# Eight adaLN blocks on one core: the task lists of all engines in a new order

**Profiler page.** How to read it: one execution, slowest core, us unless ns; L and a number is a source line. 1 busy time by engine, 2 the same in 40 slices (tenths; PEclk the granted TensorE clock), 3 DMA queues, 4 the chain that set the end, 5 groups by cost and what they waited for, 6 DMA issues and landing times.

```text
span 481.6 us, 9329 instructions
## 1 busy us (share of the span) xinstructions
PE 439.4 (91%) x3023; PEld 238.0 (49%) x3026; DVE 389.3 (81%) x1462; ACT 268.3 (56%) x571; POOL 254.9 (53%) x345
## 2 busy tenths in 40 slices
PE   3476959998999999999999999999999999999997
PEld 2222424354555554564475456544566446554655
DVE  6675847797988999888997998899989998994366
ACT  2212525684565755576566756475757565777321
POOL 5344722556167645886457556763487336434612
PEclk9855885997999999999999999999999999999999
DMA  3694370224251454224515235144244335103000
GB/s 95 177 218 103 82 177 21 87 55 108 51 160 53 108 139 137 62 49 117 180 52 136 76 95 139 52 106 109 92 128 118 75 86 136 46 3 90 1 24 22
DMA packets 40944, 45.32 MB, mean 94 GB/s; under 512 B 9448, under 2 KB 32520, under 8 KB 40896
## 3 DMA queue, kind: packets, MB, share of 16 engines
q1 hardware_dynamic: 35652, 40.92, 32.8%
q10 hardware_dynamic: 5244, 3.82, 3.1%
HBM read 33.70 MB, written 10.61 MB: 92 GB/s over the span
## 4 chain that ended last, share of the span: by engine, by line
PE 68%; DVE 12%; DMA 10%; SPq 4%; ACT 2%; issue 2%; POOL 1%; ACTq 0%; DVEq 0%
PE s_bank L1304 13%; PE s_bank L1288 12%; PE pv_bank L1323 10%; DMA q_stack<-max_rows 9%; PE gate_bank L1403 7%; PE up_bank L1418 7%; PE gate_bank L1444 5%; PE misc L1235 4%; DVE s_bank L1087 3%; DVE x_n L1044 2%; SPq L539 2%; PE misc L1267 2%; PE up_bank L1348 2%; PE misc L1377 1%; DVE stats_x L1034 1%
## 5 line engine op out<-in xcount | busy, mean ns | idle before, releaser
L1087 DVE CUSTOM_DVE_ANT_0 s_bank<-s_bank,causal_row 128x256 f32<-128x256 f32 (+3 forms) x512 | 239.7, 515 | 48.9 <-PE s_bank L1288 46.7
L906 ACT ACTIVATE probs<-s_bank 128x512 f32<-128x512 f32 x320 | 179.8, 597 | 83.1 <-PE s_bank L1304 81.6
L1304 PE MATMUL s_bank<-q_stack,k_stack 75*128 75x128 bf16 (+3 forms) x512 | 117.7, 312 | 17.3 <-DMA q_stack<-max_rows 16.4
L1288 PE MATMUL s_bank<-k_stack,q_stack 72*128 72x256 bf16 (+3 forms) x512 | 125.9, 317 | 4.8 <-DMA q_stack<-q_scr 2.6
L766 POOL TENSOR_SCALAR_AFFINE_SELECT probs<-probs 128x512 f32<-128x512 f32 (+1 forms) x96 | 76.1, 796 | 95.5 <-ACT probs L906 95.2
L1323 PE MATMUL pv_bank<-probs,v_aug 128*32 128x512 f32 (+3 forms) x1024 | 87.7, 447 | 0.2
L1304 PEld LDWEIGHTS s_bank<-q_stack,k_stack 75*128 75x128 bf16 x512 | 46.3, 100 | 81.2 <-ACT probs L906 25.1
L1288 PEld LDWEIGHTS s_bank<-k_stack,q_stack 72*128 72x128 bf16 x512 | 46.5, 102 | 67.3 <-DVE row_max L1087 38.9
L1087 DVE DVE_READ_ACCUMULATOR2_ANT row_max<- 128x1 f32 x512 | 72.3, 141 | 0.0
L1323 PEld LDWEIGHTS pv_bank<-probs,v_aug 128*32 128x32 f32 x1024 | 24.0, 109 | 35.7 <-issue 26.6
L1403 PE MATMUL gate_bank<-h2T,wg 128*128 128x512 f32 x76 | 40.8, 619 | 0.2 <-ACT h2T L927 0.2
(11 more groups left out here) (180 smaller groups left out, 500.9 us busy)
## 6 DMA issues: line engine op xcount, KB each, us to landing
k_stack<-k_scr SPq DMA_DIRECT2D x96, 96.0 KB
q_stack<-q_scr SPq DMA_DIRECT2D x93, 96.0 KB
coef_all<-coef_scr SPq DMA_DIRECT2D x28, 256.0 KB, 3.7
k_scr<-k_parts SPq DMA_DIRECT2D x32, 96.0 KB, 1.9
q_scr<-q_parts SPq DMA_DIRECT2D x31, 96.0 KB, 1.9
k_scr<-k_parts SPq DMA_DIRECT2D x32, 64.0 KB, 1.8
x_res<-in_L_attn_x SPq DMA_DIRECT2D x8, 256.0 KB, 3.8
x_in<-in_L_attn_x ACTq DMA_DIRECT2D x7, 256.0 KB, 4.0
```

The source lines that it names most:

```text
L906: nc.scalar.activation(dst, src, ACT.Exp, scale=SCALE).then_inc(exp_done, 1)
L1087: final = nc.vector.tensor_tensor_reduce(out=scores, in0=scores, in1=causal_row[:, T - w:T], scale=1.0, scalar=MASKED, op0=ALU.add, op1=AL ...
L1288: final = nc.tensor.matmul(dst[:, w * i:w * (i + 1)], q_stack[0:KROWS, h, P * qt:P * (qt + 1)], k_stack[0:KROWS, h, 0:w], start=(i == 0), ...
L1304: final = nc.tensor.matmul(dst[:, at:at + w], k_stack[0:MROWS, hh, P * j:P * (j + 1)], q_stack[0:MROWS, hh, P * j:T], start=True, stop=True)
```

**Starting point.**

| | before |
|---|---|
| median of three, lowest and highest | 481.72 us, 480.62 to 481.82 |
| the profiled execution's time | 483.31 us |
| its span | 481.6 us |
| TensorE (PE) busy | 439.4 us, 91% |
| VectorE (DVE) busy | 389.3 us, 81% |
| ScalarE (ACT), GpSimd (POOL) busy | 268.3 us, 254.9 us |
| bytes moved | 45.32 MB |

**Task.**

```python
mod = (silu(c) @ wmod).reshape(8, 6, 1, 128)         # sa, ca, ga, sb, cb, gb of each sequence
h = layernorm(x) * (1 + ca) + sa
q, k, v = heads(h @ Wq + bq), heads(h @ Wk + bk), heads(h @ Wv + bv)
att = softmax(where(causal, q @ k.T / sqrt(8), -inf))          # x: (8, 512, 128), 16 heads
x = x + ga * (layernorm((att @ v) @ Wo + bo) * gamma + beta)
h = layernorm(x) * (1 + cb) + sb
coef = top2(softmax(h @ router))                                # 8 experts, hidden width 64
x = x + gb * (sum_e coef_e * ((silu(h @ gate_e) * (h @ up_e)) @ down_e)
              + (silu(h @ sh_gate) * (h @ sh_up)) @ sh_down)
```

**Change tried.** Only the lists in `ORDER` change; every task does what it did. In the first turn TensorE's q and k of the next sequence move ahead (q behind s1.0.2, k behind s1.0.5), `centre1` moves back, and `max.0` by two units. On SP `stack` goes ahead of `max.1` in the first turn and in turns 1 and 3, and `load.2`, `max.2`, `load.3` move from one side of `xres` to the other in several turns. On ScalarE one `mods` is left at the start and seven stand between the exponentials. The lists of all turns differ in the places of many single units.

```diff
@@ -83,208 +83,206 @@
 
 ORDER = {
     "head": {
-        "pe": ("cond gates xt k q v"),
-        "dve": ("xs cond cols xn gates k q"),
-        "act": ("xt k q stack gates"),
-        "pool": ("xs late"),
+        "pe": ("cond xt gates k v q"),
+        "dve": ("xs cond xn cols gates k q"),
+        "act": ("xt k gates q stack"),
+        "pool": ("xs"),
         "sp": ("stack"),
     },
     "first": {
-        "pe": ("centre1 s1.0.0 s1.0.1 xt s1.0.2 s1.0.3 q s1.0.4 s1.0.5 s1.0.6 s1.0.7 s1.0.8 s1.0.9 s1.0.10 s1.1.0 "
-                 "s1.1.1 max.0 s1.1.2 s1.1.3 k s1.1.4 s1.1.5 s2.1.0 s2.1.1 s1.1.6 s1.1.7 s2.1.2 s1.1.8 s2.1.3 s1.1.9 "
-                 "s2.1.4 v s1.1.10 s2.1.5 s2.1.6 s1.2.0 s2.1.7 s1.2.1 s2.1.8 s1.2.2 max.1 s2.1.9 s1.2.3 pv.1.0 s1.2.4 "
-                 "pv.2.1 s1.2.5 s2.2.0 s1.2.6 s2.2.1 s1.2.7 s2.2.2 s1.2.8 pv.2.2 s1.2.9 s2.2.3 s2.2.4 s1.2.10 pv.2.3 "
-                 "s1.3.0 s2.2.5 s2.2.6 s1.3.1 s2.2.7 s1.3.2 max.2 s2.2.8 s1.3.3 pv.2.0 s1.3.4 s1.3.5 pv.3.1 s1.3.6 "
-                 "s2.2.9 s1.3.7 s2.3.0"),
-        "dve": ("xs centre0 centre1 s1.0.0 s1.0.1 s1.0.2 s1.0.3 s1.0.4 s1.0.5 s1.0.6 q s1.0.7 s1.0.8 s1.0.9 s1.0.10 "
-                 "s1.1.0 s1.1.1 s1.1.2 s1.1.3 s1.1.4 s1.1.5 s1.1.6 s1.1.7 k s1.1.8 s1.1.9 s1.1.10 s1.2.0 s1.2.1 s1.2.2"),
-        "act": ("mods0 mods1 mods2 xt mods3 mods4"),
-        "pool": ("xs xn pick0 pick1 msplit.0 pick2 q k msplit.1 s2.1.3 s2.1.7 s2.1.9"),
-        "sp": ("load.0 load.1 max.0 max.1 stack"),
+        "pe": ("xt s1.0.0 s1.0.1 s1.0.2 q s1.0.3 s1.0.4 s1.0.5 k s1.0.6 s1.0.7 s1.0.8 s1.0.9 s1.0.10 s1.1.0 s1.1.1 "
+                 "s1.1.2 centre1 s1.1.3 max.0 s1.1.4 s1.1.5 v s1.1.6 s1.1.7 s2.1.0 s2.1.1 s2.1.2 s2.1.3 s1.1.8 s1.1.9 "
+                 "s2.1.4 s2.1.5 s1.1.10 s2.1.6 s2.1.7 s1.2.0 s1.2.1 s2.1.8 s1.2.2 s1.2.3 max.1 pv.1.0 s2.1.9 s1.2.4 "
+                 "pv.2.1 pv.2.2 s1.2.5 s1.2.6 s2.2.0 s1.2.7 s2.2.1 s1.2.8 s2.2.2 s1.2.9 s2.2.3 s1.2.10 s2.2.4 s1.3.0 "
+                 "s2.2.5 s2.2.6 s1.3.1 s1.3.2 s2.2.7 max.2 pv.2.3 s2.2.8 s1.3.3 s2.2.9 s1.3.4 pv.2.0 s1.3.5 s1.3.6 "
+                 "s2.3.0 pv.3.1 s1.3.7 s2.3.1 s1.3.8 s2.3.2"),
+        "dve": ("xs s1.0.0 s1.0.1 s1.0.2 centre0 s1.0.3 s1.0.4 q s1.0.5 s1.0.6 s1.0.7 s1.0.8 s1.0.9 s1.0.10 s1.1.0 k "
+                 "s1.1.1 s1.1.2 s1.1.3 s1.1.4 s1.1.5 centre1 s1.1.6 s1.1.7 s1.1.8 s1.1.9 s1.1.10 s1.2.0 s1.2.1 s1.2.2"),
+        "act": ("xt mods0 q k max.0 -v s2.1.0 s2.1.1 s2.1.2 s2.1.3 s2.1.4 s2.1.5 mods1 s2.1.6"),
+        "pool": ("xs xn -late q pick0 msplit.0 k s2.1.3 msplit.1 s2.1.7 pick1"),
+        "sp": ("load.0 load.1 max.0 stack max.1"),
     },
     "turn1": {
-        "act": ("xin --v -q -mods5 -max.0 -k -s2.1.0 -s2.1.1 -s2.1.2 -s2.1.3 -s2.1.4 -mods6 -v -s2.1.5 -s2.1.6 "
-                 "-s2.1.7 -max.1 -s2.1.8 -s2.1.9 -s2.2.0 -s2.2.1 -s2.2.2 -s2.2.3 -s2.2.4 -s2.2.5 -s2.2.6 -s2.2.7 "
-                 "-max.2 -s2.2.8"),
-        "pool": ("xs xn -msplit.2 -s2.2.3 -s2.2.7 -s2.2.9 -msplit.3 -s2.3.3 -s2.3.7 -s2.3.9 ot"),
-        "sp": ("xres -load.2 -max.2 -load.3 -max.3 load.0 load.1 max.0 max.1 stack"),
+        "act": ("xin -v -s2.1.7 -mods2 -mods3 -max.1 -mods4 -s2.1.8 -s2.1.9 -s2.2.0 -s2.2.1 -mods5 -mods6 -s2.2.2 "
+                 "-mods7 -s2.2.3 -s2.2.4 -s2.2.5 -s2.2.6 -max.2 -s2.2.7 -s2.2.8 -s2.2.9 -s2.3.0"),
+        "pool": ("xs -s2.1.9 xn -s2.2.3 -msplit.2 -s2.2.7 wdb -s2.2.9 ot -msplit.3 -s2.3.3 -s2.3.7"),
+        "sp": ("xres -load.2 -max.2 -load.3 -max.3 load.0 load.1 max.0 stack max.1 load.2 max.2 load.3"),
...
     "turn2": {
...
-        "sp": ("xres -load.2 -max.2 -load.3 -cw -cl -max.3 load.0 load.1 max.0 max.1 stack load.2"),
+        "sp": ("xres -cw -cl -max.3 load.0 load.1 max.0 max.1 stack load.2"),
...
     "turn3": {
...
-        "sp": ("xres --fin -max.2 -load.3 -cw -cl -max.3 load.0 load.1 max.0 max.1 stack load.2"),
+        "sp": ("xres -max.2 -load.3 -cw --fin -cl -max.3 load.0 load.1 max.0 stack max.1"),
...
     "turn4": {
...
-        "sp": ("xres -max.2 -load.3 --fin -cw -cl -max.3 load.0 load.1 max.0 stack max.1"),
+        "sp": ("xres -load.2 -max.2 -load.3 -cw --fin -cl -max.3 load.0 load.1 max.0 stack max.1 load.2 max.2"),
...
     "turn5": {
...
-        "sp": ("xres -load.2 -max.2 -load.3 --fin -cw -cl -max.3 load.0 load.1 max.0 max.1 stack load.2"),
+        "sp": ("xres -load.3 -cw -cl --fin -max.3 load.0 load.1 max.0 max.1 stack"),
...
     "turn6": {
...
-        "sp": ("xres -max.2 -load.3 --fin -cw -max.3 -cl load.0 load.1 max.0 stack max.1 load.2"),
+        "sp": ("xres -load.2 -max.2 -load.3 --fin -cw -max.3 -cl load.0 load.1 max.0 stack max.1"),
...
     "final": {
...
-        "sp": ("xres -max.2 -load.3 --fin -cw -max.3 -cl load.0 load.1 max.0 max.1"),
+        "sp": ("xres -load.2 -max.2 --fin -load.3 -cw -max.3 -cl load.0 load.1 max.0 max.1"),
...
     "tail": {
...
-        "sp": ("xres --fin -max.2 -cw -max.3 -cl -fin fin"),
+        "sp": ("xres -max.2 -cw --fin -max.3 -cl -fin fin"),
...
```

**Predicted.** TensorE was taken as the limit mid-kernel, busy 58.14 of 60 us. Terms of 5.5, 2.5 and 2 us sum to 10, less some for VectorE's row maxima: about 8 us saved, 474 us predicted, range 465 to 482.

**Effect.** Faster: a run takes 3.2% less time than it did.

The changed kernel takes 465.84 us (median of four, 465.24 to 467.29); the kernel before took 481.77 us in the same session. The ratio is 0.968 with a 95% interval of 0.965 to 0.971, so 15.9 us were saved, about twice the 8 us of the forecast. Some executions of these kernels have a lower mean granted clock and take over 1.5% longer; the ratios leave them out.

The account below looks back on a forecast made before the run.

Parts of the forecast that it names:

- The SP queue in the start: First turn: third row maxima issued about 3 us sooner and landing in half the time, 5.5 us of idle time gone.
- The clock: Behind the idle time before 72 us: the stretch at granted clock 0.50 shrinks, worth perhaps 2 us.
- The modulation rows: Before the first maxima: four of five early rows leave the crowded time, saving about 2 to 3 us of waits.
- the turns behind the start: Steady turns: the new order of the same instructions gives or costs plus or minus 3 us.
- 2 us of idle time per 60 us: Middle of the kernel: TensorE busy 58.14 of 60 us, so reordering can gain or lose only about 2 us there.
- The strongest objection: Rows delay second and third maxima, steady turns fit worse by about 1 us each: 486 us; chance of slower 0.12.

Follow-up runs that it names:

- the fill: The changed kernel with 38 matmuls that nobody reads added ahead of the first turn's xt, where TensorE waits 8.9 us: ratio 0.967 (0.956 to 0.978).

**Why the prediction was right in its direction, and half too small.**

**The SP queue in the start: right.** The forecast said that in the old first turn the third row maxima wait behind the writes of the next sequence's q and k, and put 5.5 us of idle time and 2 us of clock on it. With nothing but `stack` and `max.1` exchanged in the first turn of the old kernel, the trace is 7.1 us ahead at the second sequence and stays there. The forecast named two moves for it, q and k of the next sequence earlier on TensorE and the exchange; the exchange alone was enough. In the other direction, with the engines' new lists and SP's old ones, the third maxima also left 0.29 us after their eviction began, so which of the two does it in the changed kernel, where both are in, isn't settled. With it the second maxima left at 54.89 us, 2.0 us after their eviction began, and the third at 65.91, 0.3 us after theirs; the 1.7 us lost at the second are less than the 2.9 us won at the third. The clock, put at 2 us, went both ways: between 72 and 84 us it rose from 0.50 to 1.00, but between 20 and 70 us it fell from 0.68 to 0.54. In the two profiles the whole start brought 6.4 us, where the forecast had 8.

**The modulation rows: right about the cause, the worth not borne out.** The forecast took 2 to 3 us from the wait for the first maxima. From their issue to the start of the second pass it did shorten, from 6.8 to 3.0 us, when the rows alone were moved, but no gain in the kernel's time could be measured (ratio 0.998, 0.992 to 1.005), and in that trace 0.4 us were left by the fourth maxima. In the changed kernel the first maxima are evicted 4.6 us later, as xt, q and k of the next sequence come ahead of them, and the second pass begins at 45.2 us where it began at 44.4.

**The term that was mis-sized: the turns behind the start, taken as plus or minus 3 us.** The sum of 8 us held nothing for them. They gave 10.6 us of the 17.0 us between the two profiles, in two parts that the forecast did not look for. That 465.84 us still lies in the forecast's range, 0.84 us above its lower end, is luck.

The first is 5.2 us in one place. At 109 us in the kernel before, VectorE normalises x for the first expert block while GpSimd copies two weight tiles and scales a third. Four instructions that take 1.42 to 1.51 us elsewhere took 3.51 us, the longest of them 1.58 us instead of 0.34, beside the scaling of 1.53 us; TensorE then waited 1.9 us for them and ran at half clock for most of the time until 120 us. With those copies moved 35 us up, to a stretch where GpSimd is idle, the step between two maxima that holds this place fell from 17.1 to 12.25 us. In the kernel with the modulation rows moved the same four instructions took 3.51 us too, but the clock stayed at 1.00 and the step took 14.3 us; so some 3 of the 4.9 us are the half clock that followed. The new lists did the same move among hundreds (their copies run at 66.5 us). The page "SBUF — State Buffer" of the Trainium skill (section "Who interferes with whom") says that GpSimd and a VectorE instruction in a two-port mode hold one pair of ports in turn, each for a whole instruction; the trace agrees, with 1.58 against 0.34 us.

The second is 5.4 us spread over the turns. TensorE's waits for the maxima between 110 and 440 us, in the kernel before, with the old lists and three edits, and after:

```profile
PE s_bank L1304 <- DMA q_stack<-max_rows: 6.4, 9, 1.1
```

```profile
PE s_bank L1302 <- DMA q_stack<-max_rows: 2.3, 5, 0.6
```

```profile
PE s_bank L1302 <- DMA q_stack<-max_rows: 1.1, 2, 0.9
```

In five turns of the old kernel the first group's maxima left the queue 1.9 to 3.5 us after their eviction began, behind six stack loads, where 0.3 us is usual. Taking them ahead of those loads gave 3.1 us beside the kernel without that edit. In the changed kernel they still leave 2.8 us late in two of the five turns, but TensorE waits little for it (1.1 us in all). There the gain comes from the engines' lists and not from SP's: with SP's old lists put back, the kernel gained 10.8 us behind the start, against 10.6 with the new ones. The forecast had read the 2 us of idle time per 60 us as a floor; between 240 and 300 us, 1.5 of the 1.9 us were TensorE's wait for row maxima.

**The main cause of the 15.9 us**, then, is that TensorE waits less for row maxima that stand in the transfer queue: at the start (7.1 us in the trace when the exchange was tried alone, 0.989 of the time) and in the turns behind it (3.1 us when all five late issues were taken away). The second cause is that GpSimd's copies no longer meet VectorE's normalisation (4.9 us when tried with the exchange, the clock behind it included). These three edits on the old lists took the kernel to 0.962 of its time, as far as the whole new layout or further. What the remaining 2 us of the steady gain are made of was not separated.

**The strongest objection** was that the modulation rows would hold up the second and third maxima instead, and that the new lists could fit the steady turns worse. The first did not happen: between 20 and 110 us TensorE's wait for maxima is gone from the list. The second is true of SP's lists by themselves: with SP's lists alone replaced the kernel lost in its fourth sequence 9.9 of the 12 us won in its start, because the queue waited 5.3 us for k's parts with the maxima ready behind it. The other lists of the change make k's parts early enough.

**What to carry to other kernels.**

In a queue that issues in list order, look for each latency-critical transfer at the time from its input's last write to its issue: 0.3 us was usual here, and taking away the cases of 2 to 3.5 us gave about 10 us in the old kernel's traces. Put ahead of it only transfers whose own inputs are ready, and check this turn by turn, as the same exchange, the writes of q and k ahead of the second maxima, won 7 us in one turn and lost 10 in another. Large one-time copies on GpSimd belong where VectorE's SBUF-to-SBUF work on the critical chain is not.

**What the runs showed of the hardware.**

**Half clock can last while TensorE is busy.** The changed kernel was granted 0.54 between 20 and 70 us. The one with SP's old lists, whose engine lists are the same, stayed at half clock (0.50, 1.2 of 2.4 GHz) until 84 us, although TensorE was busy without a gap:

```profile
60.00:72.00 12.00, 12.00 (x54) 3.87 (x53) 6.91 (x29) 5.08 (x10) 7.42 (x10) 0.50 0.79 195
72.00:84.00 12.00, 12.00 (x62) 6.11 (x60) 8.53 (x39) 6.79 (x12) 2.25 (x5) 0.50 0.08 24
```

The changed kernel did the same in another execution, where half clock lasted until 95 us; its windows from 60 to 84 us:

```profile
60.00:72.00 12.00, 12.00 (x54) 3.86 (x53) 6.92 (x29) 5.14 (x10) 7.43 (x10) 0.50 0.41 120
72.00:84.00 12.00, 12.00 (x62) 6.09 (x60) 8.54 (x39) 6.79 (x12) 2.25 (x5) 0.50 0.07 19
```

That execution took 476.96 us, the other profiled one 466.12. It was 11.1 us behind at the second maxima of the second sequence and 10.8 us behind at the last, so the difference arose in the start, under the lower clock. Smaller differences of this kind are 469.32 and 472.68 us for the kernel with SP's old lists, and 459.73 to 466.03 us with the fill; the fill of 38 matmuls raised the clock of one start without making the kernel reliably faster. The page "TensorE: Matmul & The Clock Gate" of the Trainium skill (section "What's actually happening") says that the gate's ramp costs under 1% of a typical kernel's span and varies from run to run; here the variation agrees, but the cost doesn't: the two executions of the changed kernel differ by 2.3%.
